# Masked head memory ahead of the slot work on VectorE, and fewer spare TensorE products at two places of a round

**Profiler page.** The page is one execution under the profiler, slowest core; times in us unless marked ns, Lnnn a source line. Parts: engine busy times, 40 slices in busy tenths (PEclk is TensorE's granted clock), DMA queues, the critical chain, the costliest instruction groups (busy, mean ns, idle before and its releaser), DMA issues.

```text
span 357.4 us, 5633 instructions
## 1 busy us (share of the span) xinstructions
PE 266.9 (75%) x1869; PEld 166.6 (47%) x1869; DVE 225.8 (63%) x516; ACT 142.9 (40%) x258; POOL 167.5 (47%) x179
## 2 busy tenths in 40 slices
PE   7566695999889998889959777567999999960000
PEld 4353463767557766476636455223355454520000
DVE  0926756189966699766991767701367777730792
ACT  4600275226954259642386335101134444440022
POOL 2021022220252664836546276777535688883272
PEclk9995899899999999999999999898999999995555
DMA  7899907789999222777714399172599997666981
GB/s 234 253 123 263 341 21 120 107 274 328 388 312 167 97 92 75 146 113 257 277 68 133 92 307 316 52 208 56 155 299 312 180 152 123 73 72 122 367 318 59
DMA packets 47262, 66.62 MB, mean 186 GB/s; under 512 B 5979, under 2 KB 33241, under 8 KB 47234
## 3 DMA queue, kind: packets, MB, share of 16 engines
q1 hardware_dynamic: 39120, 56.52, 56.4%
q0 software_dynamic: 7680, 9.47, 14.1%
q10 hardware_dynamic: 434, 0.27, 0.3%
HBM read 36.45 MB, written 28.75 MB: 182 GB/s over the span
## 4 chain that ended last, share of the span: by engine, by line
PE 46%; DVE 23%; issue 9%; ACT 9%; DMA 8%; SPq 3%; POOL 1%; POOLq 0%; DVEq 0%; ACTq 0%
PE M L1391 18%; PE O L1391 8%; PE SB L1391 6%; PE SA L1391 5%; DVE nmax L984 5%; PE O L1871 3%; DMA early<-early 2%; ACT probs L671 2%; SPq L390 2%; DVE early L1351 2%; DMA xin_d<-att_f,idx_last 2%; DMA early<-acc_d 1%; DVE xmax L975 1%; DMA early<-weights 1%; DMA acc_d<-xp_t,idx_out 1%
## 5 line engine op out<-in xcount | busy, mean ns | idle before, releaser
L535 POOL DMA_INDIRECT xin_d<-row,idx_slot x48 | 47.7, 993 | 29.9 <-issue 12.4
L630 POOL DMA_INDIRECT acc_d<-xp_t,idx_out x32 | 49.5, 1546 | 23.3 <-DVE idx_out L1319 10.6
L1391 PE MATMUL M<-ones_sq 128*128 128x512 bf16 x125 | 33.8, 408 | 1.4 <-POOL mhalf L485 1.4
L1391 PE MATMUL M<-middle 128*128 128x256 f32 (+3 forms) x144 | 27.1, 369 | 4.7 <-DMA middle<-router 1.4
L1391 PE MATMUL SA<-early 96*128 96x256 bf16 (+1 forms) x128 | 21.1, 291 | 9.6 <-DMA early<-early 5.2
L589 POOL TENSOR_TENSOR early<-early 128x1024 f32<-128x1024 f32 x3 | 6.4, 2140 | 44.7 <-ACT early L681 44.7
L869 ACT ACTIVATE xp<-M 128x96 f32<-128x96 f32 x32 | 8.0, 250 | 46.0 <-PE M L1391 46.0
L984 DVE TENSOR_REDUCE nmax<-SA 128x4 f32<-128x1024 f32 x16 | 19.5, 1219 | 10.6 <-PE SA L1391 10.6
L1391 PEld LDWEIGHTS M<-middle 128*128 128x128 f32 (+1 forms) x144 | 19.4, 189 | 11.9 <-issue 5.9
L984 DVE TENSOR_REDUCE nmax<-SB 128x4 f32<-128x1024 f32 x16 | 19.5, 1220 | 4.9 <-PE SB L1391 4.9
L1391 PE MATMUL SB<-early 96*128 96x256 bf16 (+1 forms) x128 | 20.6, 286 | 1.5 <-ACT probs L671 0.6
(11 more groups left out here) (269 smaller groups left out, 622.1 us busy)
## 6 DMA issues: line engine op xcount, KB each, us to landing
acc_d<-zeros SPq DMA_DIRECT2D x3, 2176.0 KB, 17.0
early<-early SPq DMA_DIRECT2D x48, 128.0 KB, 4.9
early<-acc_d SPq DMA_DIRECT2D x24, 256.0 KB, 6.0
xin_d<-zeros SPq DMA_DIRECT2D x1, 5136.0 KB, 19.0
early<-wgu SPq DMA_DIRECT2D x12, 384.0 KB, 6.7
middle<-wgu SPq DMA_DIRECT2D x12, 384.0 KB, 5.4
probs<-xin_d SPq DMA_DIRECT2D x20, 160.5 KB, 3.6
gu_sb<-wgu SPq DMA_DIRECT2D x8, 384.0 KB, 6.4
```

The source lines that it names most:

```text
L535: nc.gpsimd.indirect_dma_start(xin_d, bass.IndirectOffsetOnAxis(ap=idx[:, t, k:k + 1], axis=0), rows[:, t, :], None, bounds_check=SLOTS - ...
L630: nc.gpsimd.indirect_dma_start(acc_d[p % CHAINS], bass.IndirectOffsetOnAxis(ap=idx_out[:, p:p + 1], axis=0), yw[:, p % YRING, :], None, bo ...
L1391: return nc.tensor.matmul(o, l, r, start=start, stop=stop)
```

**Old kernel.**

- three runs: 359.36, 362.46 and 364.48 us
- median: 362.46 us
- span of the profiled execution (no other time of it is given): 357.4 us
- busy: TensorE, VectorE, ScalarE, GpSimd: 75%, 63%, 40%, 47% of the span
- mean granted clock of TensorE: 0.921 of full speed
- products from ones_sq, 512 columns, in all: 125

**Reference program.**

```python
# self attention: memory path and softmax path, mixed by a gate for each head
memory = einsum('bhsd,bhse->bhde', elu(k) + 1, v)
mem_out = einsum('bhsd,bhde->bhse', elu(q) + 1, memory) / denom
combined = g * mem_out + (1 - g) * softmax(q k^T * scale) v
x = layernorm(x + combined @ Wo.T)
# cross attention, gated
x = layernorm(x + sigmoid(xn @ wg.T) * (attention(xn, ctx) @ wo.T))
# experts: the top 8 of 64, at most 64 tokens in one expert
pos = sum(cumsum(oh, 0) * oh, -1) - 1
xin = zeros(E, CAP + 1, H).at[eid, slot].set(x[tok])
out = (silu(xin @ wg) * (xin @ wu)) @ wd
x = layernorm(x + sum of the 8 weighted rows of out)
```

**Patch.** Two edits. On VectorE, `memory_heads()` now stands ahead of `slots()` in each round. On TensorE, the spare products between the turning of the residual and `first(3)` go from seven to three, and those between `memory_products()` and `memory_read()` from nine to three.

```diff
@@ -1200,10 +1200,10 @@
                 if a is not None:
 
                     statistics(a, 1)
-                if b is not None:
-                    slots()
                 if c is not None:
                     memory_heads()
+                if b is not None:
+                    slots()
                 if b is None and a is None:
                     setup_values()
 
@@ -1662,7 +1662,7 @@
                     turn(M[:, 0, :], res).then_inc(S["x1_mm"], 1)
                 if a is not None:
                     if b is not None:
-                        spare_products(7, 1)
+                        spare_products(3, 1)
                     first(3)
                     first(4)
                 if b is not None:
@@ -1750,7 +1750,7 @@
                 if c is not None:
                     memory_products()
                     if b is not None:
-                        spare_products(9, 0)
+                        spare_products(3, 0)
                     if a is None:
                         context_values(0)
                     memory_read()
```

More of the change, by code:

```diff
@@ L1202, in iteration @@
                     statistics(a, 1)
+                if c is not None:
+                    memory_heads()
                 if b is not None:
                     slots()
-                if c is not None:
-                    memory_heads()
                 if b is None and a is None:
```

**Estimate beforehand.** Memory read bound by spare products and masked memory ending together, group 3's score products by seven spare products alone. 2.54 + 1.65 = 4.19 us off 357.4 gives 353.2, plus 5.06 gives 358.3 us (ratio 0.988); range 354.0 to 362.8.

**Effect.** New time over old: 0.9907, so faster.

The changed kernel takes 359.17 us in the median of 20 runs (355.4 to 364.23), the kernel before 362.02 us in 20 runs beside it (359.36 to 365.45). The ratio is 0.9907, 95% interval 0.988 to 0.9934: 2.4 to 4.3 us less, 3.4 in the middle. The forecast was a ratio of 0.988 and 358.3 us. The profiled execution has a span of 358.0 us and a time of 359.79, so 1.8 us lie around the span. That its span is no shorter than the 357.4 of before needs an explanation, and the stages give it.

The account below looks back on a forecast made before the run.

Parts of the forecast that it names:

- The memory step: End of round: with masked memory before slot work and three spare products, memory read starts 1.27 us earlier; two rounds, 2.54 us.
- The wait behind the seven products: Early in a round: seven spare products to three ends VectorE's 0.83 us wait for SB; 0.55 us kept, three rounds 1.65 us.
- the sum: Whole kernel: 2.54 + 1.65 = 4.19 us off the 357.4 us span, giving 353.2 us.
- That all of it survives to the end: Last batch and expert stage: the gain survives because all that follows is released by events that move with the round.
- the stated range: Time of the changed kernel: 354.0 to 362.8 us, taking in the partial gain at 359.6 and no change.
- Rival 1: Second round: operand transfers behind zero writes release the first score product, 0.7 us left; time 359.6 us at worst; chance 0.13.
- Rival 2: Score stage: fewer spare products let TensorE's clock fall; three short falls give 362.6 us, three of 4 us 370; chance 0.08.
- the stretch at 204 to 206 us: Cited against a clock fall: clock held at 1.00 with TensorE busy 0.43 of 2 us, emptier than anything the change leaves.
- the three signs of being wrong: Clock fall inside a round; operand transfer releasing the first score product; rounds shorter but stage after 205 us longer by as much.
- The 5.06 us on top of the span: Whole kernel: the median of three earlier runs lay 5.06 us above the profiled span; added to 353.2 for 358.3 us.

Follow-up runs that it names:

- e1: Kernel before with only the masked memory moved ahead of the slot work, nine and seven spare products kept; ratio to before 1.0001.
- e2: Kernel before with only the nine spare products ahead of the memory read cut to three; ratio to before 1.001.
- e4: Changed kernel with zero instead of three spare products at both places; ratio to before 0.9878 in six runs.
- e5: Changed kernel plus seven spare products where TensorE waits 1.76 us for the last residual; ratio to before 0.9921.
- e6: Changed kernel with 46 instead of 28 spare products ahead of the expert stage; ratio to before 0.9927.
- e7: Changed kernel plus seven spare products in the wait for the last residual and 46 instead of 28 ahead of the expert stage; ratio to before 0.9888.
- e8: Kernel before with seven spare products cut to three after the residual's turning, plus seven in the wait for the last residual; ratio to before 0.9956.
- e9: Kernel before plus seven spare products in the wait for the last residual; ratio to before 1.0016.
- e11: Changed kernel plus zero writes one round earlier, seven spare products in the last residual's wait, 46 instead of 28 ahead of experts; ratio to before 0.9867, median 356.56 us.
- e3: Kernel before with only the seven spare products after the residual's turning cut to three; ratio to before 1.0018.
- e10: Changed kernel with the zero writes issued one round earlier, behind the features of the next batch; ratio to before 0.9902.
- e12: The changed kernel measured again without alteration, on the same chip; ratio to before 0.987.

**Why the prediction was right, and what it missed.**

**The memory step** was right in mechanism and size: 1.26 and 1.28 us in its two rounds (what is left of 1.83 and 1.85 us without the 0.57 of the other step), with the read 0.54 us behind its products. e1 and e2 show that it needs both edits. **The wait behind the seven products** was right too: 0.57 us where 0.55 was worked out, and e4 shows that the third maximum is the new limit. Together the two full rounds give 1.83 and 1.85 us; in the profiles without a fall of the clock (e5, e6, e7) the third gives 0.56 or 0.57. That is 4.25 us, for the 4.19 of the sum.

**That all of it survives to the end** was too good. The measured 3.4 us hold the sum within their interval, near its upper end. In the profile of the change 4.25 - 1.26 - 0.15 = 2.84 us are left: 1.26 us went at the wait for the last residual and 0.15 us at 181 us, both by the clock, and other executions lose some to the transfers as well. The time alone is weak evidence for the sum, since the stated range took in no change at 362.5 us too; what bears it out is the rounds.

**Rival 1, the transfers,** had 0.7 us in hand by one execution's row. The zero writes ahead of them go at a rate that differs between executions, and in four of six profiles the margin was used up. What was wrong here is the chance of 0.13, drawn from a single trace; the size, up to 1.0 us, was below what I had allowed.

**Rival 2, the clock,** was right in kind and wrong in place. I argued from TensorE's idle time at the two edited places, and there the clock holds, even in e2 and e4. I cited the stretch at 204 to 206 us as proof of robustness; it was the weak spot. The eight kernels with seven spare products left or with the wait filled never fell there (before, e1, e2, e5, e7, e8, e9, e11). Of the six with three or none and no fill, five fell (after, e3, e4, e10, e12) and e6 did not, at 1.25 to 1.58 us each. The instructions of the stretch are the same in these six and in before, e1 and e2; what differs is when it comes in the run, and what the clock did before. e6 and e12 have the same code up to there, and only their earlier stages took different times. All five that fell had fallen once already some 25 us before; before and e6 had not; e1 and e2 had, and held at the wait. I take it that shorter rounds moved the wait to a worse moment, but this is argued and not shown: no run varied the start alone, or took the early fall away and nothing else.

That the wait has a part in it is supported by e8 and e11, the two profiles with the early fall and the wait filled: the stage takes 6.15 and 6.16 us there, against 7.41 to 7.74 in the five. The times of e3 and e8 point the same way, with intervals that overlap a little.

Two of the three signs of being wrong that I had set did show: the clock row has a fall inside a round, and in e5, e6 and e7 a transfer of operands releases the first score product. The third showed in part: in the profile of the change the rounds shorten by 1.83, 1.85 and 0.42 us, and the stage behind them is 1.26 us longer. They cost a part of the gain and left the steps themselves as forecast. The granted clock was not 1.00 from 70 to 200 us but fell at 181 us, for 0.15 us of time (38.92 against 38.77 in kernels without it). It fell in this round, between 178 and 191 us, in nine of the fourteen profiles (after, e1, e2, e3, e4, e8, e10, e11, e12). No single edit decides it, since e1, e2 and e3 have one edit each and show it, while e5, e6 and e7 have both and don't. Whether the edits have a part in it stays open, as there are only two profiles without any (before, e9), and it fell in neither.

**The 5.06 us on top of the span** were no overhead. The profiled run of the changed kernel has 1.8 us around its span; the execution profiled before was a quick one, of some 359.2 us by that. It did no harm, since sum and ratio go by the difference.

The Trainium skill ("TensorE: Matmul & The Clock Gate", section "Why this matters for your kernels") advises against longer idle gaps between bursts of matmuls. The trace agrees in direction at the 1.76 us wait: it was followed by the half clock in five of nine profiles when left idle, and in none of five when filled. It gives no case for the spare products that were taken out: at their two places the clock stayed at 1.00, in e2 with 1.16 us of wait and in e4 with 0.53.

**What to carry to other kernels.**

Where filler products and a real dependence end within 0.14 us of each other, neither edit alone shows anything (1.000 and 1.001 here) and both together do; test them together before dropping either. Put filler only where the engine would wait, and read for each piece what it would wait for without it. A gain of half a per cent can be returned by the clock at an untouched wait tens of microseconds later, as in e3's profile, so compare stage by stage, and take more than one profile before a margin of 0.7 us is called safe.

**What the runs showed of the hardware.**

TensorE's clock goes with much of the scatter between runs of one kernel: over the 20 runs of the changed kernel the span goes from 353.6 us at a mean granted clock of 0.917 to 362.4 at 0.880, with a correlation of -0.81. That doesn't show which of the two sets the other. A wait of 1.16 us with work on either side (e2) left the clock at 1.00; one of 1.76 us, in the same program text, was followed by 0.50 in five executions and by 1.00 in four. Writes of zeros to memory, 6.5 MB in three transfers, went through the queue in 15.9 to 17.8 us of issuing when behind weight loads, and in 9.9 and 9.8 us when issued one round earlier, ahead of them (e10, e11).
